# Second attention of a two-layer graph attention kernel: the copy of turned chunks out of their bank moves from the scalar engine to the vector engine

### Which function is being tuned?

```python
def _L1_gnn_ref(x, adj, weight, bias, node_w, edge_w):
    node_att = jax.nn.softmax(x @ node_w, axis=0)
    h = x @ edge_w
    e = h @ h.T
    e = jnp.where(adj > 0, e, NEG_BIG)
    edge_att = jax.nn.softmax(e, axis=1)
    combined_att = node_att * edge_att
    support = x @ weight
    output = adj * combined_att @ support
    return output + bias

x = _layernorm(x + _L0_gnn_ref(x, adj, ...), axis=-1)
x = _layernorm(x + _L1_gnn_ref(x, adj, ...), axis=-1)
```

### What was edited?

The copy of the turned chunk (`unload`) is an `ACT.Copy` activation before and a `tensor_copy` of the vector engine after, with the same waits, operands and order of chunks. It stands at the beginning of a step, ahead of the masks; the vector engine's loop gets a ninth step for it, in which it does only the copy. The scalar engine keeps the save to `e_row`.

```diff
--- before.py
+++ after.py
@@ scalar engine
-            def unload(t, i):
-                n, rows = TURN[t, i], turned_rows(t, i)
-
-                act.wait_ge(s["eT_ps"], n + 1)
-
-                if n >= 2:
-                    act.wait_ge(e_stored[n % 2], 16 * (n // 2))
-                nc.scalar.activation(e_col[:, n % 2, rows, :].rearrange("p i n -> p (i n)"),
-                                     bank[3][:, rows.start * P:IC], ACT.Copy).then_inc(s["eT_out"], 1)
...
                     if i == 0 and t >= 3:
                         exps(t - 1, 0)
-                    for step in turned_at(t, i):
-                        unload(*step)
                     if (t, i) in TURN:
                         save(t, i)
@@ vector engine
+            def unload(t, i):
+                n, rows = TURN[t, i], turned_rows(t, i)
+
+                dve.wait_ge(s["eT_ps"], n + 1)
+
+                if n >= 2:
+                    dve.wait_ge(e_stored[n % 2], 16 * (n // 2))
+                nc.vector.tensor_copy(e_col[:, n % 2, rows, :].rearrange("p i n -> p (i n)"),
+                                     bank[3][:, rows.start * P:IC]).then_inc(s["eT_out"], 1)
...
             for t in range(NT + 1):
-                for i in range(NC):
-                    for c in masked_at(t, i) if t < NT else ():
+                for i in range(NC + 1):
+                    for step in turned_at(t, i):
+                        unload(*step)
+                    for c in masked_at(t, i) if t < NT and i < NC else ():
                         mask_piece(t, c)
                         if PIECE[t, c] == last_piece(t):
                             row_max(t)
```

### Where does the old version spend its time?

How to read it: one execution, slowest core, us unless ns; L and a number is a source line. 1 busy time by engine, 2 the same in 40 slices (tenths; PEclk the granted TensorE clock), 3 DMA queues, 4 the chain that set the end, 5 groups by cost and what they waited for, 6 DMA issues and landing times. The chain is left out here.

```text
span 2398.0 us, 58098 instructions
## 1 busy us (share of the span) xinstructions
PE 2349.6 (98%) x23701; PEld 1619.6 (68%) x23701; DVE 1612.5 (67%) x4451; ACT 1481.4 (62%) x2584; POOL 261.9 (11%) x337
## 2 busy tenths in 40 slices
PE   6899999999999999999999999999999999999998
PEld 3445999999999999999544445554544454444443
DVE  6689999999999999999753333333334344454553
ACT  2358889898989898989432433535444444444442
POOL 0000000000000000000000111111111221222331
PEclk9999999999999999999999999999999999999999
DMA  8786263737464645413542555656666677899996
GB/s 218 195 147 119 46 116 86 117 81 116 91 109 104 108 102 97 108 37 112 123 103 52 143 125 138 143 139 152 145 161 174 172 180 182 200 205 209 220 233 133
DMA packets 630955, 326.31 MB, mean 136 GB/s; under 512 B 475800, under 2 KB 572832, under 8 KB 628640
## 3 DMA queue, kind: packets, MB, share of 16 engines
q1 hardware_dynamic: 609552, 280.65, 51.0%
q0 software_dynamic: 16896, 33.56, 8.7%
q10 hardware_dynamic: 4240, 8.39, 1.1%
HBM read 182.46 MB, written 91.29 MB: 114 GB/s over the span
## 5 line engine op out<-in xcount | busy, mean ns | idle before, releaser
L1037 PE MATMUL bank<-xs,mask 128*128 128x130 f16 (+1 forms) x16384 | 923.4, 219 | 2.1 <-DVE mask L1151 1.4
L1037 PEld LDWEIGHTS bank<-xs,mask 128*128 128x128 bf16 x16384 | 922.9, 97 | 2.9 <-DVE mask L1151 1.6
L1070 ACT ACTIVATE sign<-f2b,f 128x512 bf16<-128x512 f32 x1016 | 661.2, 720 | 94.3 <-DVE mask L1151 83.4
L1661 PE MATMUL bank<-v,pT 128*128 128x512 f16 x3072 | 691.8, 379 | 2.5 <-DMA pT<-low_row 1.4
L1151 DVE TENSOR_SCALAR mask<-sign,qm 128x512 bf16<-128x512 bf16 x1976 | 575.4, 345 | 7.1 <-PE bank L1037 3.2
L1661 PEld LDWEIGHTS bank<-v,pT 128*128 128x128 f16 x3072 | 300.1, 98 | 336.6 <-DMA pT<-low_row 2.4
L1634 PE MATMUL bank<-hT 128*128 128x512 f16 (+3 forms) x1728 | 366.8, 362 | 2.3 <-PEq L1252 2.3
L1140 DVE TENSOR_TENSOR sign<-sign,aT 128x1024 bf16<-128x1024 bf16 x508 | 346.8, 683 | 1.4 <-ACT sign L1070 1.3
L1764 DVE CUSTOM_DVE_ANT_0 pr<-bank,neg 128x512 f32<-128x512 f32 (+3 forms) x144 | 92.9, 645 | 361.9 <-PE bank L1634 360.3
L1634 PEld LDWEIGHTS bank<-hT 128*128 128x128 f16 x1728 | 166.1, 98 | 181.1 <-issue 4.9
L1706 ACT ACTIVATE e_col<-bank 128x512 f32<-128x512 f32 (+2 forms) x136 | 75.7, 556 | 304.6 <-PE bank L1648 295.8
(11 more groups left out here) (167 smaller groups left out, 1516.2 us busy)
## 6 DMA issues: line engine op xcount, KB each, us to landing
adj_scratch<-in_adj_dram POOLq DMA_DIRECT2D x32, 1024.0 KB, 9.5
neg<-adj_scratch SPq DMA_DIRECT2D x256, 128.0 KB, 2.6
e_scratch<-e_col SPq DMA_DIRECT2D x112, 256.0 KB, 3.0
pr<-e_scratch SPq DMA_DIRECT2D x15, 1024.0 KB, 6.0
y_scratch<-x_in SPq DMA_DIRECT2D x32, 256.0 KB, 3.0
f2b<-f_scratch SPq DMA_DIRECT2D x32, 256.0 KB, 3.2
y<-y_scratch SPq DMA_DIRECT2D x8, 1024.0 KB, 5.6
x_scratch<-y SPq DMA_DIRECT2D x8, 1024.0 KB, 4.3
```

What stands on the lines that cost most here:

```text
L1037: op = nc.tensor.matmul(slot(h % 2, i)[:, 0:w], mask[q % 2][:, t4, br, it * P:(it + 1) * P], xs[:, h, bass.ds(q * 4 + t4, 1), br, pt, 0:w] ...
L1070: last = nc.scalar.activation(sign[q % 2][:, u, j, :], f2b[:, h % 2, :], ACT.Sign, bias=k.f12[:, h, bass.ds(q * 4 + 2 * u + j, 1)])
L1661: last = nc.tensor.matmul(bank[6 + t % 2][:], pT[:, g // 2, a, g % 2 * 4 + j, :], v[:, b, g * 4 + j, :], start=(g == 0 and j == 0 and a == b),
```

### How fast was the old version?

| what | value |
|---|---|
| measured time, median of 3 | 2395.7 us |
| profiled execution: own time / span | 2399.79 us / 2398.0 us |
| granted TensorE clock, mean | 0.994 |
| busy over the span: PE / DVE / ACT / POOL | 2349.6 / 1612.5 / 1481.4 / 261.9 us |
| PE busy, 1300 to 1350 us and 1350 to 1400 us | 46.91 and 45.28 of 50 us each |
| PE busy, 1500 to 2100 us | 600 of 600 us |
| PE busy, 2100-2200, 2200-2300, 2300-2398 us | 97.95, 98.97, 89.95 us |
| DVE / ACT busy, 1350 to 1400 us | 17.04 / 23.97 us |
| the copies to `e_col` on ACT | 136, median 597 ns |
| PE's transposes waiting for such a copy, whole span | 8.6 us in 7 waits |
| PE's value matmuls waiting for transposed P, 2100 us on | 2.6 us in 3 waits |

### What did the forecast say?

TensorE was taken to bound the second attention, with no idle time from 1500 to 2100 us. The terms 1.3 + 2 - 0.5 gave about +2.8 us, so 2398.5 us, with a range of 2393 to 2404 us.

### What happened to the run time?

The edit hardly moved the run time (+0.32%).

The changed kernel takes 2404.0 us (median of 8 runs, 2401.29 to 2407.01), the kernel before 2396.66 us beside it (8 runs, 2392.97 to 2399.84). The ratio is 1.0032, with a 95% interval of 1.0023 to 1.0041. The profiled execution took 2402.43 us, with a span of 2400.6 us.

A forecast was written before the change was run, and what follows sets the result against it.

The forecast's parts named there:

- The copies are worth nothing elsewhere: Outside the early and late waits: taking 136 copies of 0.6 us off the scalar engine gains nothing.
- The copy behind the low part adds 1.3 us to the longest wait: Early tiles: the vector engine's copy stands behind the low part, running until 1357.8 us; the wait grows about 1.3 us.
- The other early waits come from the copy that waits for its store; it holds back the mask, and with it the next stores: 2 us: Tiles 0 and 1: copies waiting for stores delay masks and later stores, about 2 us over some three pairs of chunks.
- The copies of the late tiles start 0.15 us earlier, minus 0.5 us in all: Three waits between 2160 and 2220 us: copies start about 0.15 us earlier, waits stay, minus 0.5 us in all.
- the price of a wait: In the sum over TensorE's waits: each added idle microsecond counted as one microsecond, with no term for slower matmuls afterwards.
- The rival, by which the scalar engine would deliver P earlier and remove the waits for transposed P: Earlier exponentials and high parts remove transposed-P waits (2.6 us) and late copy waits: about 2390 us; faster by over 0.2%, chance 0.12.

### Why was the prediction right in direction and short in size?

The main cause of the 7.3 us is that, in the first three of 32 tiles, TensorE waits longer for the copy of a turned chunk (10.2 instead of 5.5 us in the traces), and that behind some of these waits it runs matmuls at half its clock. With only these tiles' 24 copies on the vector engine the kernel took 2406.2 us, beside 2396.9 before; with only them left on the scalar engine, 2397.8.

- **The copies are worth nothing elsewhere.** Right for the copy itself. TensorE has no idle time from 1500 to 2100 us before and after, and with 112 copies on the vector engine the time can't be told from the time before (ratio 1.0005, 0.9996 to 1.0014). A copy of 128x512 got longer, 691 instead of 597 ns, and that does not matter where nothing waits. For this the Trainium skill has a table of costs (VectorE: DVE Perf Modes, the section on the TRN2 errata), from which an estimate for a copy of 512 elements out of PSUM, without any speed-up by a perf mode, is 658 ns on the vector engine and 570 ns on the scalar engine. The traces agree on the order and the difference, and are about 30 ns above both.
- **The copy behind the low part adds 1.3 us to the longest wait.** Right. From the start of the high part to that of the copy it was 0.95 us on the scalar engine and 2.21 us on the vector engine, 1.26 us more. Moved alone, this one copy lengthened the wait from 2.16 to 3.59 us.
- **The other early waits come from the copy that waits for its store; it holds back the mask, and with it the next stores: 2 us.** Right in part, and the size is near partly by luck. A copy that waits for its store did hold back a mask, but the path was another: not through three pairs of stores, but once, at the end of tile 0, through the mask and the save to the exponentials of tile 0, which started 1.44 us later and so lengthened the same long wait. With the copy of that wait alone back on the scalar engine, where no low part stands in front of it, the wait was still 3.54 instead of 2.16 us. The waits of copies for a store did not move along, but fell from 8.9 us in six to 3.4 us in three between 1320 and 1400 us. Two of the other early waits, 0.78 us each, never came from a store: in the kernel before their copies start when the transposes are done. They grew by 0.10 us each, about what the copy itself got longer. With the one at the end of tile 1 (1.79 to 2.46 us) the smaller waits added 0.88 us.
- **A third wait was missed.** At the end of tile 2 only 0.83 us of logits stand between two turns, a copy stands behind a low part of tile 1, and the transposes behind it waited 1.2 us, where they had not waited before. The same rule, a copy behind a low part, had been applied to only one of the places where little lies between two turns. With that copy put ahead of the low part the wait was 0.21 us.
- **The copies of the late tiles start 0.15 us earlier, minus 0.5 us in all.** Right: each of three waits fell by about 0.2 us, together from 3.1 to 2.5 us.
- **The step that failed is the price of a wait.** The sum took an idle microsecond of TensorE as a microsecond, and put what may follow it at nothing, without a reason. In tile 1 the matmuls behind the waits of 4.81 and 2.46 us ran in part at a granted clock of 0.50, the 1.2 GHz level, and 12 matmuls took 4.44 instead of 2.75 us. In the later starts of TensorE's instructions this is 1.68 us twice, 3.4 of 8.0 us. The forecast of +2.8 us lacked this term and the 1.1 us in tile 2. The measured 2404.0 us lies at the very upper edge of its range of 2393 to 2404 us, and the outcome, slower by over 0.2%, had been given a chance of 0.28, against 0.6 for no change beyond 0.2%.
- **The rival, by which the scalar engine would deliver P earlier and remove the waits for transposed P,** did not come true in a way that can be shown. These waits were 1.3 us instead of 2.6 us in the changed kernel's trace. But they were 1.3 us as well in the kernel with one early copy moved, whose late copies all stay on the scalar engine, and up to 2.1 us in others with those copies on the vector engine. So they vary without the change, by as much as the difference.

In all: +2.7 (longest wait) +0.9 (smaller waits) +1.1 (tile 2) +3.4 (clock) -0.6 (late copies) -1.3 (transposed P, perhaps chance) = +6.2 us. By the starts of TensorE's last matmuls it is 6.05 us in the two traces, and 7.3 us between the medians of 8 runs. The difference between the two lies inside the spread of 6 to 7 us among runs of one kernel.

How much of the loss is clock in a typical run can be estimated from the mean granted clock of each run. It averages 0.9945 over 8 runs of the changed kernel, 0.9936 over the 5 runs with only the first three tiles' copies moved, and 0.9953 over 24 runs of the kernel before. As 0.001 of a span of 2400 us is 2.4 us, this puts about 2 us and 4 us on the clock. All waits for copies together grew from 8.6 us to 12.8 and 13.4 us in the traces, by 4.2 and 4.8 us, which makes 6.2 and 9.0 us, beside 7.3 and 9.3 us measured. The estimate is rough, as the clocks are given to 0.001 and count idle stretches too. The clock term that the forecast lacked is thus some 2 us in a typical run, and 3.4 us in the one that was traced; the waits are the larger part.

### What carries over to other kernels?

A short operation that TensorE waits for should not stand in another engine's list behind work that waits for a third engine: what counts is not how busy the new engine is, but what stands ahead of the operation at the few places where the steps are short. Look at the head and the tail of a pipeline apart from its steady state, as moving 112 of the 136 copies cost nothing that could be told from noise here (at most 3.4 us), and the 24 at the head cost 7 to 9 us. Where a change lengthens a wait of TensorE by a microsecond or two, look also at the granted clock of the matmuls behind it, as that can add about as much again (1.68 us behind a wait of 2.46 us here), or nothing.

### What did the runs show of the hardware?

Full clock after a wait does not depend on the length of the wait alone. The 12 matmuls of 512 columns behind a wait of TensorE took:

| wait, us | kernel | 12 matmuls, us |
|---|---|---|
| 1.79 | before | 2.75 |
| 2.16 | before | 2.75 |
| 2.39 | all copies but one on the vector engine, end of tile 1 | 4.44 |
| 2.46 | changed | 4.44 |
| 3.06 | two copies ahead of the low part, in tile 1 | 2.75 |
| 3.06 | two copies ahead of the low part, end of tile 1 | 4.17 |
| 3.54 | all copies but one on the vector engine | 4.39 |
| 3.59 | only one copy on the vector engine | 2.75 |
| 3.94 | masks ahead of the copies in the first three tiles | 5.23 |
| 4.81 | changed | 4.44 |

The wait of 2.3 us ahead of the second attention is the same in both kernels. In the trace of before the 36 matmuls behind it took 9.49 us, in the changed kernel's trace 7.93 us (first row before, second row changed):

```profile
1318.07 9.49 PE L1634 MATMUL bank<-hT 128*128 128x512 f16 x36 [2.32 <-PEq L1252]
...
1316.18 7.93 PE L1634 MATMUL bank<-hT 128*128 128x512 f16 x36 [2.32 <-PEq L1252]
```

Over the eight kernels traced, the same 36 matmuls behind the same wait took 9.47 to 9.62 us four times and 7.93 us four times. The traces of before and after thus differ by 1.6 us in a part that the change does not touch, and for this and other reasons one pair of traces doesn't give the 7.3 us.

The level itself is seen in the kernel with the masks first (stretch, length, busy us by engine, granted clock, DMA share, GB/s):

```profile
1361.00:1366.00 5.00, 5.00 (x14) 1.93 (x13) 1.10 (x3) 0.60 (x1) 2.47 (x4) 0.50 0.94 202
```

There a matmul of 512 columns starts every 422 ns (5.06 us from 1361.32 to 1366.38, over 12), and at full clock every 216 ns (2.59 us from 1357.42 to 1360.01, in the kernel before). The Trainium skill (TensorE: Matmul & The Clock Gate, the section on its first part, the HAM clock gate) states 426.7 and 215.7 ns for the two levels, 1.2 and 2.4 GHz, which the traces bear out within about 1%. The same section says that the moment at which the clock changes varies from run to run, because what sets it does not restart with the kernel. The eight traces agree: the edits do not touch those 36 matmuls or the wait in front of them, and still the clock behind it differs.
